# Graph layers with sorted edges: one turned span of 128 nodes for each group of 1024 edges, gathers listed straight

**Profile.** One profiled execution on the slowest core, in us unless ns is written; L12 is line 12 of the kernel. 1 busy time (PEld: TensorE's weight loads), 2 busy tenths in 40 slices (PEclk: granted clock), 3 DMA queues, 4 the chain that ended last, 5 costly groups with the idle time before them and its releaser, 6 DMA issues. The chain is left out here.

```text
span 2807.3 us, 35689 instructions
## 1 busy us (share of the span) xinstructions
PE 1670.0 (59%) x8162; PEld 1378.0 (49%) x8163; DVE 1142.9 (41%) x2897; ACT 743.3 (26%) x1619; POOL 1418.2 (51%) x1504
## 2 busy tenths in 40 slices
PE   2537777777634899901443333435777777741995
PEld 1225556555533788701333333324666566541994
DVE  4852222222226333367434343335333344456224
ACT  1100000000014222200344444434444444410342
POOL 0047777777500222161477777757777777720000
PEclk9878888888855999955655555557899889875997
DMA  2023333333280111121211111114444444411001
GB/s 76 30 62 88 88 90 89 89 89 92 60 295 19 50 59 56 53 80 34 55 27 26 26 27 26 28 19 111 111 113 110 110 112 112 112 40 38 0 0 46
DMA packets 126398, 192.81 MB, mean 69 GB/s; under 512 B 37228, under 2 KB 86730, under 8 KB 126368
## 3 DMA queue, kind: packets, MB, share of 16 engines
q0 software_dynamic: 55360, 118.60, 16.7%
q1 hardware_dynamic: 58304, 57.09, 6.6%
q10 hardware_dynamic: 12704, 16.80, 1.7%
HBM read 169.44 MB, written 22.90 MB: 69 GB/s over the span
## 5 line engine op out<-in xcount | busy, mean ns | idle before, releaser
L460 PE MATMUL banks<-G,S 128*128 128x257 f32 (+1 forms) x3136 | 831.4, 430 | 341.0 <-DMA G<-t_neigh,idx 180.7
L460 PEld LDWEIGHTS banks<-G,S 128*128 128x128 f32 x3136 | 671.9, 217 | 486.5 <-issue 325.5
L412 POOL DMA_INDIRECT G<-t_gat,idx x392 | 450.0, 1148 | 130.4 <-issue 115.4
L412 POOL DMA_INDIRECT G<-t_neigh,idx x392 | 442.5, 1129 | 129.0 <-issue 110.3
L412 POOL DMA_INDIRECT GA<-t_as,idx x392 | 370.7, 946 | 136.9 <-issue 109.1
L1292 PE MATMUL banks<-ident,ga_rep 128*128 128x128 f32 x784 | 203.0, 440 | 323.5 <-ACT ga_rep L1267 323.5
L1292 PEld LDWEIGHTS banks<-ident,ga_rep 128*128 128x128 f32 x784 | 174.6, 328 | 352.0 <-DVE macc L1335 207.4
L1310 DVE CUSTOM_DVE_ANT_0 off<-off,banks 128x512 bf16<-128x512 bf16 x294 | 186.6, 684 | 302.4 <-PE banks L1292 302.4
L178 ACT ACTIVATE rstd<-rstd 128x25 f32<-128x25 f32 x6 | 1.4, 225 | 785.2 <-DVE rstd L171 785.2
L525 DVE TENSOR_TENSOR acc<-acc,banks 128x514 f32 x49 | 33.9, 691 | 422.7 <-PE banks L460 422.7
L1275 ACT ACTIVATE off<-drow,id_big 128x512 bf16<-128x512 int16 x294 | 189.1, 706 | 0.0
(11 more groups left out here) (270 smaller groups left out, 2181.9 us busy)
## 6 DMA issues: line engine op xcount, KB each, us to landing
W<-in_L_ffn_w ACTq DMA_DIRECT2D x2, 8192.0 KB, 38.6
drow<-t_rel SPq DMA_DIRECT2D x98, 128.0 KB, 2.9
drowb<-t_rel SPq DMA_DIRECT2D x49, 256.0 KB, 3.4
t_moe<-yout SPq DMA_DIRECT2D x58, 128.0 KB, 1.7
G<-t_neigh,idx POOLq DMA_INDIRECT x392, 2.8
GA<-t_as,idx POOLq DMA_INDIRECT x392, 2.4
G<-t_gat,idx POOLq DMA_INDIRECT x392, 2.8
t_gat<-HL SPq DMA_DIRECT2D x25, 130.0 KB, 2.8
```

The costliest lines, as they stand in the source:

```text
L412: pool.indirect_dma_start(into[s][:, k * pitch:k * pitch + width], None, table, bass.IndirectOffsetOnAxis(ap=at[:, s * tiles + k:s * tiles ...
L460: mm = pe.matmul(bank[:, 0:width], S(k)[:, at:at + P], rows_[:, k * width:(k + 1) * width], start=(k == 0), stop=(k == GT - 1))
```

**Starting point.**

| what | us |
|---|---|
| median of 3 executions (2811.11 to 2814.13) | 2812.19 |
| span of the profiled execution (no other time of it is recorded) | 2807.3 |
| PE busy | 1670.0 (59%) |
| POOL busy | 1418.2 (51%) |
| DVE busy | 1142.9 (41%) |
| ACT busy | 743.3 (26%) |
| PE matmuls of both sums (L460, 3136): busy; idle before them | 831.4; 341.0 |
| VectorE, comparison of two SBUF operands (L506), 49 of 2048 elements: mean | 2.294 |
| VectorE, product of two SBUF operands (L1599), 49 of 2048 elements: mean | 2.292 |
| VectorE, set-up subtraction on 49 x 1024 elements (L273): time | 0.745 |

**Reference program.**

```python
# layer 1: mean of the sources' sparse projections
h_sparse = _maxk(feat @ W_neigh, 32)             # 32 largest of 256 kept
summed = segment_sum(h_sparse[src], dst, num_segments=n)
neigh = summed / jnp.maximum(deg, 1.0)[:, None]
x = x + feat @ W_self + neigh

# layer 3: attention over edges and own loops, 4 heads of 64
h = (x @ W).reshape(n, HEADS, C)
logits = leaky_relu(a_src[src] + a_dst[dst], 0.2)
ex = exp(logits - segment_max(logits, dst)[dst])
denom = segment_sum(ex, dst)
out = segment_sum((ex / denom[dst])[:, :, None] * h[src], dst)
x = x + relu(out + bias)
```

**Modification.**

- Targets of a group are turned into `dst mod 128`, as long as they lie less than 128 nodes above the group's first target; one selector of 128 columns and eight products into one PSUM bank then hold the group's sum, and two multiply-adds with a 0/1 mask by partition (`turn`) put it on the two blocks that it may touch. Targets farther off get a code that no column has and are left to the branch for them, which no group of these inputs takes.
- GpSimd lists all gathers in straight code and reads the indices from `src_i` itself; the copies, their semaphore and the loop are gone.
- The comparison that makes the first sum's selector reads the node numbers from PSUM (`iota_ps`), and the product of rows and attention weights reads the weights from PSUM; ScalarE writes them twice, to PSUM and beside the rows.
- In the attention stage, VectorE in place of ScalarE makes the group's window of target logits, with the same masks.
- The set-up makes the codes and masks, with more operations than before; the edges that fill up the last group point to node 3125 instead of 3199.

```diff
-                for j, shift in ((0, 7), (1, 5)):
...
+                def coded(out, d, far, low, high):
+
+                    done(dve.tensor_single_scalar(low, d, P - 1, ALU.bitwise_and))
+                    done(dve.tensor_tensor(high, d, low, ALU.subtract))
+                    done(dve.scalar_tensor_tensor(high, high, float(P), far, ALU.add, ALU.mult))
+                    done(dve.tensor_tensor(out, high, low, ALU.add))
...
+                done(dve.tensor_scalar(far_r[:], rows[0][:], first[0][:], float(P), ALU.subtract, ALU.is_ge))
+                coded(rel[0][:], rows[0][:], far_r[:], low_r[:], high_r[:])
...
+                done(dve.tensor_scalar(turn[0][:], start_in[:], node_id[:, 0:1], None, ALU.is_le))
+                done(dve.tensor_scalar(turn[1][:], start_in[:], node_id[:, 0:1], None, ALU.is_gt))
...
+                coded(dst_code[:], dst_i[:], far_c[:], low_c[:], high_c[:])
...
+        def gather_groups(pool, s_free, s_arr, table, into, width, tiles, groups):
+
+            for g in range(groups):
+                s = g % SLOTS3
                 pool.wait_ge(s_free, g + 1)
-                hold(pool)
                 pitch = into[s].shape[1] // tiles
                 for k in range(tiles):
                     pool.indirect_dma_start(
                         into[s][:, k * pitch:k * pitch + width], None, table,
-                        bass.IndirectOffsetOnAxis(ap=at[:, s * tiles + k:s * tiles + k + 1],
+                        bass.IndirectOffsetOnAxis(ap=src_i[:, g * tiles + k:g * tiles + k + 1],
                                                   axis=0)).then_inc(s_arr[s], 16)
-
-            def three(g, half, count, copied):
-
-
-                pool.wait_ge(s_free, g + 1)
-                pool.tensor_copy(idx[half][:, 0:count * tiles],
-                                 src_i[:, bass.ds(g * tiles, count * tiles)]).then_inc(s_ix, 1)
-                pool.wait_ge(s_ix, copied + 1)
-                for s in range(count):
-                    gather(g + s, s, idx[half])
...
-        def sum_rows(pe, S, rows_, width, at, bank):
+        def sum_rows(pe, S, rows_, width, bank):
 
             for k in range(GT):
-                mm = pe.matmul(bank[:, 0:width], S(k)[:, at:at + P], rows_[:, k * width:(k + 1) * width],
+                mm = pe.matmul(bank[:, 0:width], S[:, k * P:(k + 1) * P], rows_[:, k * width:(k + 1) * width],
                                start=(k == 0), stop=(k == GT - 1))
             return mm
...
+        def add_turned(dve, acc, lo, g, width, bank, added):
+
+            for half in range(2):
+                av = acc[:, bass.ds(lo * width + half * width, width)]
+                dve.scalar_tensor_tensor(av, bank[:, 0:width], turn[half][:, bass.ds(g, 1)], av,
+                                         ALU.mult, ALU.add).then_inc(added, 1)
...
+            iota_ps = psum[7][:, 0:P]
...
                     dve.tensor_tensor(S[s][:].rearrange("p (k d) -> p k d", k=GT),
-                                      iota[:].unsqueeze(1).broadcast_to([P, GT, WIN * P]),
-                                      dst_rel[:, cols(g, GT)].unsqueeze(2).broadcast_to([P, GT, WIN * P]),
+                                      iota_ps.unsqueeze(1).broadcast_to([P, GT, P]),
+                                      dst_code[:, cols(g, GT)].unsqueeze(2).broadcast_to([P, GT, P]),
                                       ALU.is_equal).then_inc(s_sel, 1)
...
-                    for j in range(WIN):
-                        mm = sum_rows(pe, lambda k: S[s][:, k * WIN * P:(k + 1) * WIN * P], G[s], AW, j * P,
-                                      psum[2 * s + j])
-                    mm.then_inc(s_mm, 1)
+                    sum_rows(pe, S[s], G[s], AW, psum[s]).then_inc(s_mm, 1)
...
+            def weights_of(s):
+
+                return psum[6][:, s * GT * HEADS:(s + 1) * GT * HEADS]
...
-                        ins = act.activation(S[s][:, k * WIN * P:(k + 1) * WIN * P], iota[:], ACT.Abs,
-                                             bias=dst_rel[:, bass.ds(g * GT + k, 1)], scale=-1.0)
+                        ins = act.activation(S[s][:, k * P:(k + 1) * P], iota[:], ACT.Abs,
+                                             bias=dst_code[:, bass.ds(g * GT + k, 1)], scale=-1.0)
...
                     act.wait_ge(s_lg, g + 1)
+                    act.activation(weights_of(s), lg[s][:], ACT.Exp).then_inc(s_ex, 1)
                     act.activation(G[s][:].rearrange("p (k w) -> p k w", w=MSG)[:, :, D:MSG],
-                                   lg[s][:].rearrange("p (k h) -> p k h", h=HEADS), ACT.Exp).then_inc(s_ex, 1)
+                                   lg[s][:].rearrange("p (k h) -> p k h", h=HEADS), ACT.Exp).then_inc(s_exg, 1)
...
+                    dve.tensor_scalar(AMw[s][:], AM3[:, bass.ds(lo * AP3, AP3)], turn[0][:, bass.ds(g, 1)], None,
+                                      ALU.mult).then_inc(s_amh, 1)
                     dve.wait_ge(s_dr[s], i * 16 + 16)
-                    for j in range(WIN):
-                        ins = dve.tensor_scalar(T[:, j * GE:(j + 1) * GE], drow[s][:], node_id[:, j:j + 1], None,
-                                                ALU.is_equal)
-                    ins.then_inc(s_T, 1)
+                    dve.tensor_scalar(T[:], drow[s][:], node_id[:, 0:1], None, ALU.is_equal).then_inc(s_T, 1)
+                    dve.wait_ge(s_amh, g + 1)
+                    dve.scalar_tensor_tensor(AMw[s][:], AM3[:, bass.ds(lo * AP3 + AP3, AP3)], turn[1][:, bass.ds(g, 1)],
+                                             AMw[s][:], ALU.mult, ALU.add).then_inc(s_amw, 1)
...
                     hv = Gv[:, :, 0:D].rearrange("p k (h c) -> p k h c", c=C)
-                    wv = Gv[:, :, D:MSG].unsqueeze(3).broadcast_to([P, GT, HEADS, C])
+                    wv = weights_of(s).rearrange("p (k h) -> p k h", h=HEADS).unsqueeze(3).broadcast_to(
+                        [P, GT, HEADS, C])
                     dve.tensor_tensor(hv, hv, wv, ALU.mult).then_inc(s_wt, 1)
...
-                    dve.wait_ge(s_acc, g + 1)
-                    av = acc[:, bass.ds(lo * MSG, WIN * MSG)].rearrange("p (j w) -> p j w", j=WIN)
-                    dve.tensor_tensor(av, av, window_sums(s, MSG), ALU.add).then_inc(s_acc, 1)
+                    dve.wait_ge(s_acc, g * 2 + 1)
+                    add_turned(dve, acc, lo, g, MSG, psum[s], s_acc)
```

More of the change, by code:

```diff
@@ L38 @@
 SLOTS3 = 3
-WIN, WIN32 = 2, 3
+WIN32 = 3
 NORM = 5
@@ L134, in program @@
         ident = sb(ctx, "ident", [P, P])
-        iota = sb(ctx, "iota", [P, WIN * P])
+        iota = sb(ctx, "iota", [P, P])
         block_neg = sb(ctx, "block_neg", [P, NT])
@@ L138, in program @@
         src_i = sb(ctx, "src_i", [P, NG * GT], I32)
-        shift = sb(ctx, "shift", [P, 1])
-        dst_rel = sb(ctx, "dst_rel", [P, NG * GT])
-        base = sb(ctx, "base", [P, NG])
+        dst_code = sb(ctx, "dst_code", [P, NG * GT])
+        turn = [sb(ctx, "turn_low", [P, NG]), sb(ctx, "turn_high", [P, NG])]
         base32 = sb(ctx, "base32", [P, MG])
@@ L211, in program @@
             lo_b = [sb(st, "lo_b", [P, NG * 4], I32), sb(st, "lo_b32", [P, MG * 4], I32)]
-            ids = sb(st, "ids", [P, WIN * P], I32)
+            ids = sb(st, "ids", [P, P], I32)
+            base = sb(st, "base", [P, NG])
+            start_in = sb(st, "start_in", [P, NG], I32)
+            low_r = sb(st, "low_r", [NG, GE], I32)
+            far_r = sb(st, "far_r", [NG, GE])
+            high_r = sb(st, "high_r", [NG, GE])
+            low_c = sb(st, "low_c", [P, NG * GT], I32)
+            far_c = sb(st, "far_c", [P, NG * GT])
+            high_c = sb(st, "high_c", [P, NG * GT])
             s_tail = sem(st, "tail_zeroed")
@@ L251, in _ @@
                                         pattern=[[-1, P]], channel_multiplier=1))
-                for dst, step, per_partition in ((iota, 1, 0), (node_id, P, 1), (block_neg, -P, 0)):
+                for dst, step, first_, per_partition in ((iota, 1, 0, 0), (node_id, P, 0, 1), (block_neg, -P, -P, 0)):
                     wide = dst.shape[1]
-                    done(pool.iota(ids[:, 0:wide], pattern=[[step, wide]], base=0, channel_multiplier=per_partition))
+                    done(pool.iota(ids[:, 0:wide], pattern=[[step, wide]], base=first_,
+                                   channel_multiplier=per_partition))
                     done(pool.tensor_copy(dst[:], ids[:, 0:wide]))
@@ new lines, in _ @@
+                r = rng[0]
+                done(dve.tensor_reduce(r[:, 0:1], rows[0][:], AX.X, ALU.min))
+                done(dve.tensor_reduce(r[:, 1:2], rows[0][:], AX.X, ALU.max))
+                done(dve.tensor_copy(r[:, 3:4], r[:, 0:1]))
+                done(dve.tensor_tensor(r[:, 2:3], r[:, 1:2], r[:, 0:1], ALU.subtract))
+                done(dve.tensor_copy(first[0][:], r[:, 0:1]))
+                done(dve.tensor_single_scalar(r[:, 0:3], r[:, 0:3], 7, ALU.arith_shift_right))
+                done(dve.tensor_scalar(r[:, 1:3], r[:, 1:3], 1.0, None, ALU.add))
```

(146 more changed lines are left out.)

10 lines of the change are left out of this document (removed).

**Outcome.** The kernel now needs 7.2% less time.

The changed kernel takes 2608.2 us (median of 4, 2607.96 to 2608.87) against 2811.65 us for the kernel before (median of 4, 2809.86 to 2814.13): a ratio of 0.9277, 95% interval 0.9263 to 0.929, or 203 us less. The profiled execution's own span is 2606.6 us, 200.7 us shorter than that of before.

What follows compares the result with a forecast made beforehand. The prediction took GpSimd's listing of gathers to bound the three stages where the change acts. It summed 2812 - 208 (stages) + 5 (selections) - 8 (stage ends) + 8 (set-up) to about 2610 us, 8 in 10 between 2590 and 2665.

Steps and rivals of the forecast that it cites:

- GpSimd bounds the three stages: Three gather stages: GpSimd lists 392 gathers each at 1.25 us, so each falls to 490 us, 1470 us for three.
- 208 us less 5 that stay: Three gather stages: 1678 us with index copies falls to 1470, 208 less; 5 us left to fast VectorE selections.
- the place of the operand decides: Gathers beside long VectorE operations: two SBUF operands hold GpSimd up (2.47 us); one in PSUM frees it (0.95 us).
- the rival: Attention stage: long VectorE operations stop GpSimd regardless, keeping 49 delays of about 1.3 us; about 2675 us, no separate chance given.
- the fast VectorE selections: VectorE selections that still read SBUF alone: 5 us of the 208 us gain is left to them.
- the index copies would give their time back: GpSimd's index copies, which go: their 18.1 us counted in the 1678 us before.
- one difference: Three stages plus index copies, 1678 us before, against 1470 us after: 208 us less.
- half the matmuls matter only at the ends of the two sums: Half the matmuls and selector work leave waiting engines: only the ends of two stages shorten, some 4 us each.
- the longer set-up costs 8 us: Set-up: about ten more operations of up to 0.75 us, with waits some 8 us, all on the path.
- a straight list might stall on fetched code: 1176 straight gathers fetched as new code: stalls over 0.18 us each eat the gain; 0.2 us gives 2845; slower overall 0.04.
- the sum: The forecast's total for the whole kernel: 2812 - 208 + 5 - 8 + 8, about 2610 us.

**Why the prediction was right.**

The kernel became faster because GpSimd, which lists 1176 gathers one behind the other and sets the pace of three stages, is no longer held up. Before, VectorE read two operands of a 2.29 us operation from SBUF once in each group of the two sums, and a gather that began during it took up to 3.1 us instead of 0.95 us. With one operand of each such operation moved to PSUM and nothing else changed, the kernel before took 2662.0 instead of 2806.0 us, 144 us of the 203; with the gathers listed straight from the indices in place and nothing else, 2747.0 us, the other 59.

- That GpSimd bounds the three stages, at 0.95 + 0.30 us a gather and 490 us a stage: right. The stages take 491.1, 489.9 and 494.4 us, and no interval between gathers is over 0.31 us. The loss was read rightly too: 208 us less 5 that stay were forecast for the three stages, 199.0 measured.
- That the place of the operand decides and not the mere length of the operation: right, and the rival, that a long VectorE operation stops GpSimd wherever its operands lie, with 2675 us, fell. With the two operands put back into SBUF in the changed kernel it took 2701.2 us, and the product, 2293 ns there and 2288 ns with the weights in PSUM, stretched the attention sum's gathers from 957 to 1147 ns on average. The Trainium skill ("SBUF — State Buffer", section "Who interferes with whom") states that an instruction of VectorE with two SBUF inputs contends with a GpSimd instruction that reads SBUF, and that one with at most one SBUF input, outside of the two-port modes, doesn't. By that rule the trace agrees: with one operand in PSUM the gathers beside both long operations stay at 949 and 957 ns.
- That the fast VectorE selections, which read SBUF alone, would keep about 5 us: right in kind. In the attention sum gathers took 3.2 us in all beyond 0.95 us each, 2.7 us of it in gathers that began beside the selection of `T`.
- That the index copies would give their time back: right. The forecast put copies and gaps into one difference. With the straight list alone the kernel before gained 59 us, where the lengthened intervals between gathers in the trace before came to 54.
- That half the matmuls matter only at the ends of the two sums, 4 us each: right, 3.6 and 4.7 us. With every sum of the changed kernel made a second time it took 2609.5 us, about 7 us more by the ratios, whose intervals overlap.
- That the longer set-up costs 8 us: about right, the first gather starts 6.7 us later.
- That a straight list might stall on fetched code, 2845 us: it didn't; 0.30 us of issue remain for each gather, as in the loop.

One thing the sum did not keep apart: in the first sum the change both halves the comparison and moves its operand. With the operand in SBUF and 1024 elements, gathers took 20.8 us in all beyond 0.95 us each, with 2048 elements 71.4 us, and with the operand in PSUM and 2048 elements 0.2 us. So there either measure alone brings most of the gain, and only in the attention sum, where the product keeps its 2048 elements, is PSUM needed for it.

**What to carry to other kernels.**

Where GpSimd lists gathers back to back, look at the longest gathers beside the mean and at what VectorE does in them: one long operation with two SBUF operands in each group cost 1.5 us a group here, with VectorE busy for only 41% of the span. Moving one operand to PSUM costs a copy or a second activation and leaves the operation's own time as it was. Work taken off an engine that waits for the gathers, here half of TensorE's products, moves the end of the stage by a few microseconds and no more.

**What the runs showed of the hardware.**

A held gather ends a fixed time after the operation that held it. In the two sums of the kernel before and of the changed kernel with the operands put back in SBUF, 179 gathers began during such an operation and were held; 178 of them ended 0.81 to 0.85 us behind its end, wherever in it they had begun. Twenty more began in its first 0.04 us or its last 0.18 us and took 1.00 us at most. As an undisturbed gather takes 0.95 us, only 0.13 us or so of a held one are done by then. A gather that was already under way is not held, and an index copy that begins during the operation is (kernel before, first sum):

```profile
416.08 0.95 POOL L412 DMA_INDIRECT G<-t_neigh,idx  x1 [0.30 <-issue]
416.11 2.29 DVE L506 TENSOR_TENSOR S<-iota,dst_rel 128x2048 f32<-128x2048 f32 x1 [0.18 <-issue]
417.03 1.43 POOL L421 COPY idx<-src_i 128x24 int32 x1
```

The 143 gathers that had begun ahead of such an operation, ran into it and had met none before took 0.97 us at most, and the operation was not longer for them (2.28 to 2.32 us, the halved one 1.22 to 1.25 us). The copy took 1.43 us, against 0.21 us undisturbed. The cost of such operations grew faster than their length: for 49 of them in the first sum, 71.4 us at 2.29 us each and 20.8 us at 1.23 us.

The Trainium skill ("SBUF — State Buffer", section "Who interferes with whom") says of VectorE's two-port modes that whichever of the two engines issues first gets the shared ports for the whole instruction, and that the other blocks fully. For two SBUF operands the trace shows half of that: a gather that began during the operation ended only behind it, but a gather under way held up no VectorE operation.
